# Three mixtures of experts in a transformer tower: expert weights multiplied in at the input, expert outputs summed in PSUM by two column tiles

## The chip, the cores and the metric

One core of a Trainium2 chip runs the whole program in one launch. The metric is the device time of one execution in microseconds (us), the median of several runs. All arithmetic of the mixtures is in float32, for which every product on TensorE appears in the trace as two records (two passes over the moving operand); a transpose appears as one.

## The reference, cut to what matters

The reference is a tower of four layers over 64 sequences of 256 tokens with 64 channels (16,384 rows). Each layer has an attention and a feed-forward part. Three of the feed-forward parts are mixtures of experts over rows x (64 values):

- f0 (layer 0): 16 experts, 64 to 128 to 64 with relu and biases b1, b2; softmax over the two largest gate logits; then a layer norm of x + mixture, and the result is added to the tower's h.
- f2 (layer 2): 8 experts, silu(x w1) * (x w3) with 170 hidden values, then w2; two experts for each row, no biases.
- f3 (layer 3): 8 experts, 64 to 256 to 64 with relu and biases; one expert for each row, with a capacity that is counted along all rows; then non-finite values are clamped.

For one row: `sum_e g[e] * (relu(x w1[e] + b1[e]) w2[e] + b2[e])`, with g[e] = 0 for the experts not chosen. The kernel computes all experts for all rows, and so g[e] may as well be multiplied in at another point: as g[e] >= 0, `g * relu(z) = relu(g * z)`, and in f2 `g * (silu(a) * b) = silu(a) * (g * b)`.

## The kernel before, in words

The rows are worked off in 32 groups of 512 (4 tiles of 128). Each of the three stages f0, f2, f3 is one run of `Mixture.run`, with a written order of work for TensorE, VectorE (DVE), ScalarE (ACT) and GpSimd (POOL); semaphores tie them together, and each engine works strictly in its written order.

For each group: VectorE normalises the rows (L242, f2: L243), TensorE transposes them (L281), ScalarE copies them to SBUF as `f_xT` (L294), duplicated on partitions 0 to 63 and 64 to 127. TensorE computes gate logits (`router`, L2506), VectorE chooses the experts in 17 to 21 small steps that each wait for the one before (`choose`, L2694 to L2759).

A *chunk* is 128 hidden values of an expert (f0 and f3 have 16 chunks in a group, f2 has 12). `hidden` (L2522) computes two chunks at a time: two products with 64 rows of weights each, one on the upper and one on the lower half of the array's rows, for 512 moving columns. ScalarE applies relu and bias (L2604), or silu in f2 (L2601), where VectorE multiplies with the second product (L2774). `outputs` (L2546, L2550) has the hidden values as stationary operand, a tile of 128 rows at a time, and w2 (64 columns) as the moving one. VectorE multiplies the outputs of an expert pair with the rows' weights (`weigh`, L2765), GpSimd adds them up (L2644, L2652), VectorE finishes (`final`). In f0 and f3 the biases b2 come in through a product with the transposed weights (L2574, L2578). `hidden` runs two or three pairs ahead of `outputs`, and does not depend on `choose`.

Of the kernel before, what the change touches and what calls it, by code (L numbers as in the profile page):

```python
# [37 lines left out]
    ("ident", P, 0), ("coef", 4 * C, 0), ("rank", 16, 0),  # L38
    ("a0_qk", 128, 0), ("a0_v", C, 0), ("a0_lnw", 2, 0), ("a0_qkb", 2, 0), ("a0_vb", C, 0), ("a0_bias", 4 * P, 0),
    ("a0_scale", 1, 0), ("a0_o", C, 0), ("a0_ob", C, 0), ("a0_g2", C, 0), ("a0_b2", C, 0),  # L40
    ("f0_gw", E0, 1), ("f0_gb", E0, 1), ("f0_w1", E0 // 2 * F0, 1), ("f0_b1", E0, 1), ("f0_w2", E0 * C, 1),
    ("f0_b2", GT * C, 1), ("f0_g", C, 1), ("f0_b", C, 1),
# [9 lines left out]
    ("f2_ln", 1, 6), ("f2_gw", E2, 6), ("f2_w1", 6 * P, 6), ("f2_w3", 6 * P, 6), ("f2_w2", 16 * C, 6),  # L52
    ("a3_q", C, 7), ("a3_k", C, 7), ("a3_v", C, 7), ("a3_mask", 4 * P, 7),
    ("f3_gw", E3, 8), ("f3_gb", E3, 8), ("f3_w1", E3 * P, 8), ("f3_b1", 2 * E3, 8), ("f3_w2", 2 * E3 * C, 8),
    ("f3_b2", GT * C, 8), ("tri", P, 8), ("ones", P, 8),
# [23 lines left out]
class Count:  # L79
# [11 lines left out]

    def close(self, groups, extra=0):
        self.base += self.credit + groups * self.per + extra
        self.per = self.credit = 0
# [14 lines left out]
class Core:  # L109


    def __init__(self, nc, ctx):
        self.nc, self.ctx = nc, ctx
        self.off, total, self.starts = image_offsets()
        self.h = ctx.enter_context(nc.sbuf_tensor("h", [P, TILES + 2 * GT, C], F32))
# [46 lines left out]
class Front:  # L162
# [4 lines left out]

    def __init__(self, K, kind, eps, dup=False, scale=None, bias=None, src=None, kept=None):
        self.K, self.kind, self.eps, self.dup = K, kind, eps, dup
# [93 lines left out]
    def finish(self, v, i):  # L263
# [3 lines left out]
        for j in range(GT):  # L267
            if self.dup:
                ins = self.last(K.xn[:, j, :, :], self.tile(j).to_broadcast([P, 2, C]), j)
            else:  # L270
                ins = self.last(K.xn[:, j, 0, :], self.tile(j), j)
# [2149 lines left out]
class Mixture:  # L2421
# [5 lines left out]
    def __init__(self, K, kind, load, front, E, NC, w1, w2, b1=None, w3=None, gw=None, gb=None, b2=None, kept=None):  # L2427
        self.K, self.kind, self.load, self.front, self.kept = K, kind, load, front, kept
        self.E, self.NC, self.w1, self.w2, self.b1, self.w3, self.gw, self.gb, self.b2 = E, NC, w1, w2, b1, w3, gw, gb, b2

    def run(self):
        K, nc, E, NC = self.K, self.K.nc, self.E, self.NC
        kind, front, kept, biased = self.kind, self.front, self.kept, self.b2 is not None
        gated = self.w3 is not None

        D, NP = E // 2, NC // 2
        per = NC // D
        LP, R = (3, 12) if gated else (2, 8)
# [803 lines left out]
```

## Time and profile before

| | us |
|---|---|
| median of 3 runs (8860.26 to 8866.12) | 8864.88 |
| the profiled execution | 8869.37 |
| its span from the first to the last instruction | 8867.5 |
| TensorE matmul busy in the span | 7555.6 (85%) |
| TensorE weight load busy | 5366.9 (61%) |
| VectorE busy | 5637.7 (64%) |
| ScalarE busy | 4245.7 (48%) |
| GpSimd busy | 2646.1 (30%) |
| mean granted clock of TensorE | 0.911 of full |

The mixtures lie at about 931 to 1777 us (f0), 6553 to 7483 us (f2) and 8004 to 8846 us (f3). The rest of the span is attention, which the change does not touch. In the rows below, the number behind a record's shape, such as x4, counts records; a line's busy time is the union of them.

### The profile page before, as it was taken

Reading aid. Unit: us, or ns where it says so; the run is one execution under the profiler, and the core shown is the slowest. Engines: PE = TensorE matmul, PEld = TensorE weight load, DVE = VectorE, ACT = ScalarE, POOL = GpSimd, SP = SyncE. Lnnn points to the kernel's source line nnn. Section 1 sums busy time; section 2 is a strip of 40 time slices with the busy share of each in tenths; the row PEclk is TensorE's granted clock in tenths of the full one; section 3 lists DMA queues with packets and bytes.
Section 4 is the critical chain, followed back from the end, with each engine's and each line's share of the span. In section 5 each row is a group of like instructions: output and inputs, shape, how many; then the busy total and the mean of one; then the engine's idle time right before and its main releaser. Section 6 shows DMA issues by size and latency. Waiting matters only on the chain. (4 is left out here: it accounts for less than half of the span.)

```text
span 8867.5 us, 159289 instructions
## 1 busy us (share of the span) xinstructions
PE 7555.6 (85%) x55632; PEld 5366.9 (61%) x55632; DVE 5637.7 (64%) x15123; ACT 4245.7 (48%) x11820; POOL 2646.1 (30%) x3117
## 2 busy tenths in 40 slices
PE   1777899999999999999855999967778888769998
PEld 0455677767776666666533666644445555447776
DVE  1556677756665677777665666677767776554554
ACT  0222344456665777777611888834433333223443
POOL 5111455533443000000043555434432222002222
PEclk9766999999999999999955999978889999779999
DMA  1000000000000000000000000000000000000000
GB/s 29 1 1 1 1 1 1 1 1 2 2 2 13 2 2 2 2 2 2 1 0 1 2 2 2 2 1 1 1 1 1 1 1 1 1 1 1 1 1 20
DMA packets 22974, 23.54 MB, mean 3 GB/s; under 512 B 20784, under 2 KB 20912, under 8 KB 21808
## 3 DMA queue, kind: packets, MB, share of 16 engines
q1 hardware_dynamic: 18096, 13.09, 0.5%
q8 instruction: 460, 7.54, 0.4%
q0 software_dynamic: 4096, 0.27, 0.1%
q14 instruction: 322, 2.64, 0.1%
HBM read 9.16 MB, written 4.19 MB: 2 GB/s over the span
## 5 line engine op out<-in xcount | busy, mean ns | idle before, releaser
L1357 DVE TENSOR_REDUCE negmax<-bank 128x2 f32<-128x512 f32 (+4 forms) x2176 | 1145.9, 573 | 593.7 <-PE bank L1331 562.2
L1416 POOL TENSOR_TENSOR probs<-probs,rden 128x512 f32<-128x512 f32 (+2 forms) x1408 | 1047.2, 770 | 1391.9 <-DVE rden L1366 1091.5
L2546 PEld LDWEIGHTS bank<-weights,f_hidden 128*128 128x128 f32 x10240 | 1236.0, 192 | 296.8 <-issue 291.1
L2546 PE MATMUL bank<-weights,f_hidden 128*128 128x64 f32 x10240 | 1309.1, 275 | 0.0
L2604 ACT ACTIVATE f_hidden<-bank,weights 128x512 f32<-128x512 f32 x1032 | 653.2, 684 | 970.0 <-PE bank L2522 970.0
L1387 ACT ACTIVATE probs<-bank,negmax 128x128 f32<-128x128 f32 (+1 forms) x2560 | 1050.7, 436 | 120.9 <-DVE negmax L1357 115.6
L2522 PE MATMUL bank<-f_xT,weights 64*128 64x512 f32 x3624 | 994.6, 641 | 99.5 <-DVE f_hidden L2774 51.9
L1340 PE MATMUL bank<-weights,probs 128*128 128x128 f32 x6912 | 999.8, 277 | 18.9 <-POOL probs L1416 14.7
L1340 PEld LDWEIGHTS bank<-weights,probs 128*128 128x128 f32 x6912 | 779.5, 142 | 316.9 <-issue 234.6
L1404 ACT ACTIVATE probsT<-bank 128x512 f32<-128x512 f32 (+2 forms) x960 | 543.2, 566 | 842.8 <-PE bank L1340 840.4
L2644 POOL TENSOR_TENSOR f_sum<-f_sum,f_weighted 128x512 f32<-128x512 f32 x416 | 526.6, 1266 | 1222.4 <-DVE f_weighted L2765 1217.6
L228 POOL TENSOR_SCALAR rwork<-mv 128x4 f32<-128x4 f32 x364 | 83.0, 228 | 2620.6 <-DVE mv L204 2556.9
L1404 DVE COPY probsT<-bank 128x512 f32<-128x512 f32 (+2 forms) x960 | 603.7, 629 | 251.4 <-PE bank L1340 240.5
L1389 ACT ACTIVATE probs<-bank,negmax 128x128 f32<-128x128 f32 (+1 forms) x2048 | 690.2, 456 | 12.6 <-DVE negmax L1357 10.8
L1387 ACT ACTIVATION_READ_ACCUMULATOR probs<-bank,negmax 128x1 f32 x2560 | 567.7, 222 | 0.0
L1325 PE MATMUL bank<-a_kT,a_qT 64*128 64x128 f32 (+1 forms) x4096 | 502.6, 342 | 8.3 <-ACT probs L1387 5.3
L2765 DVE TENSOR_TENSOR f_weighted<-bank,f_weights 128x512 f32<-128x512 f32 x512 | 352.0, 688 | 226.6 <-PE bank L2546 200.5
L2601 ACT ACTIVATE f_gate_part<-bank 128x512 f32<-128x512 f32 x390 | 211.7, 594 | 534.6 <-PE bank L2522 534.2
L1325 PEld LDWEIGHTS bank<-a_kT,a_qT 64*128 64x128 f32 x4096 | 376.1, 188 | 136.5 <-issue 68.4
L1331 PE MATMUL bank<-masks 128*128 128x128 bf16 (+2 forms) x2944 | 456.4, 267 | 0.0
L2522 PEld LDWEIGHTS bank<-f_xT,weights 64*128 64x128 f32 x3624 | 289.8, 186 | 272.2 <-DVE f_hidden L2774 103.9
L1325 PE MATMUL bank<-f_kT,f_qT 64*128 64x128 f32 (+1 forms) x4096 | 440.0, 344 | 2.1 <-ACT probs L1389 1.5
(335 smaller groups left out, 12783.2 us busy)
## 6 DMA issues: line engine op xcount, KB each, us to landing
out<-h SPq DMA_DIRECT2D x8, 512.0 KB, 6.7
turn_rows<-in_turns,ids POOLq DMA_INDIRECT x128, 2.3
weights<-in_image SPq DMA_DIRECT2D x1, 1296.0 KB, 8.3
weights<-in_image SPq DMA_DIRECT2D x1, 1284.5 KB, 14.6
weights<-in_image SPq DMA_DIRECT2D x1, 1240.0 KB, 9.0
masks_in<-in_masks SPq DMA_DIRECT2D x1, 960.0 KB, 4.8
weights<-in_image SPq DMA_DIRECT2D x1, 933.0 KB, 11.0
weights<-in_image SPq DMA_DIRECT2D x1, 714.5 KB, 6.3
```

The lines of the kernel that those rows point to most:

```text
L1325: ins = pe.matmul(b[:, c:c + w], lhsT, rhs, start=n == 0, stop=False, skip_group_check=True)
L1331: ins = pe.matmul(b[:, c:c + w], K.wb[:, 0, :], m, start=False, stop=True, skip_group_check=True)
L1340: ins = pe.transpose(K.bank[TURN_BANKS[k]][:, c:c + P], self.p[:, self.slot(u, t, self.RP), k, c:c + P], K.W("ident"))
L1357: ins = v.tensor_reduce(self.nm[:, t % 4, k, r:r + n], b[:, c:c + n * w].rearrange("p (a b) -> p a b", a=n), AX.X, ALU.max, negate=True)
L1387: ins = a.activation(self.p[:, s, k, x], b[:, x], ACT.Exp, bias=self.nm[:, t % 4, k, r:r + 1], accum_out=self.sums[:, s, k, r:r + 1])
L1389: ins = a.activation(self.p[:, s, k, x], b[:, x], ACT.Exp, bias=self.nm[:, t % 4, k, r:r + 1])
L1404: ins = eng.activation(self.pT[:, s, k, 0:n], src, ACT.Copy) if who == "act" else eng.tensor_copy(self.pT[:, s, k, 0:n], src)
L1416: ins = p.tensor_tensor(x, x, self.rd[:, s, k, r:r + n].rearrange("p (a b) -> p a b", b=1).to_broadcast([P, n, w]), ALU.mult)
L2522: return pe.matmul(out[:, :], w[r, (c // 2) * P:(c // 2 + 1) * P], xs[u][r, :], start=True, stop=True)
L2546: ins = pe.matmul(bank[:, at:at + C], hT[:, c % R, j * P:(j + 1) * P], self.w2[:, w * C:(w + 1) * C], start=(opens and j == 0 and e == 0) ...
L2604: a.activation(hT[:, c % R, :], z[:, :], ACT.Relu, bias=self.b1[:, c:c + 1]).then_inc(hr.sem, 1)
L2644: p.tensor_tensor(acc[:, u, :, :, :].rearrange("p a b c -> p (a b c)"), (acc[:, u, :, :, :] if m else first[:, :, :, :]).rearrange("p a b ...
```

## The change

The output side is turned round: w2 becomes the stationary operand (64 columns) and the hidden values the moving one (512 columns); the two chunks of a step go to the two column halves of the array and accumulate over all experts of the group in one PSUM bank. The expert weights are therefore multiplied in before: f0 and f3 multiply the transposed rows (so z = (g x) w1), f2 the input of the w3 product.

- New on TensorE: `turn_weights` (four transposes of the weights), `weight_rows` (a product with a 0/1 matrix that spreads two experts' weights of 512 rows over 128 partitions, contraction over 16 or 8), a product with b2 over 16 or 8, in f0 one that adds x (`f0_back`), and `gather` (four products that turn the sum back and fold its two halves).
- New on VectorE: `scale_rows` (128x512, one for each expert pair). New on ScalarE: `move_weights` (64x512), `move_out` (128x512), `move_total` (128x256). f2: GpSimd adds the kept rows to h.
- Gone: `weigh` and the additions on GpSimd, the output products by tiles, the bias operand of relu. b1 goes in through a constant row: the normalised rows keep 63 of 64 channels and a 1 (the 64 sum to zero), and `constant_row` rewrites w1 and the gate once ahead of f0 and of f3, in a block of its own.
- f2's two rest pieces of 42 hidden values for each expert pair become a step with 84 of 128 columns, and its w3 product contracts over 128 rows. `hidden` runs 2 steps ahead of `outputs` in f0 and f3, 1 step in f2. A step is two chunks: 8 in a group of f0 and f3, 6 in f2.

The core of the diff (new side; the loops give the written order of each engine):

```diff
+                def weight_rows(p):
+                    i, m = p // D, p % D
+                    r = 32 * (p % len(g_banks))
+                    gtr.reach(pe, i + 1)
+                    xgr.reach(pe, p + 1 - len(g_banks))
+                    pe.matmul(g_banks[p % len(g_banks)][:, :], choose_rows[r:r + E, m * P:(m + 1) * P], gT[r:r + E, i % 2, :],
+                              start=True, stop=True).then_inc(gps.sem, 1)
+                def hidden(t):
...
+                        if gated:
+                            gtd.reach(pe, c - 1)
...
+                            xgr.reach(pe, p + 1)
+                            hr.reach(pe, c - 3)
+                            pe.matmul(K.bank[c % 4][:, :], self.w1[r, s * P:(s + 1) * P], xg[r, p % 4, :], start=True,
+                                      stop=True).then_inc(hps.sem, 1)
...
+                def outputs(t):
...
+                        ins = pe.matmul(B5[C * k:C * k + C, :], self.w2[0:high(c), w * C:(w + 1) * C], hT[0:high(c), c % R, :],
+                                        start=s == 0 and (k == 1 or gated), stop=s == ST - 1, skip_group_check=True)
+                    ins.then_inc(eo.sem, 1)
...
+                for i in range(GROUPS):
+                    for s in range(ST):
+                        t = i * ST + s
...
+                        if s == {"f0": 4, "f3": 4, "f2": 2}[kind] and i + 1 < GROUPS:
+                            turn_weights(i + 1)
+                        if t + ahead < GROUPS * ST:
+                            hidden(t + ahead)
+                        outputs(t)
+                        if s == 1 and i:
+                            gather(i - 1)
+                        if s == 3 and kind == "f3" and i + 1 < GROUPS:
+                            places(i + 1)
...
+            def _(a):
...
+                for i in range(GROUPS):
+                    for s in range(ST):
+                        t = i * ST + s
+                        chunk(2 * t)
+                        if s == 0 and i:
+                            move_out(i - 1)
+                        if s == 2 and i:
+                            move_total(i - 1)
+                        chunk(2 * t + 1)
...
-                    v.tensor_tensor(prod[:, m % 2, :, :, :], K.bank[4 + m % 2][:, :].rearrange("p (j e c) -> p j e c", j=GT, e=2),
-                                    g[:, u, :, 2 * m:2 * m + 2].rearrange("p j (e c) -> p j e c", c=1).to_broadcast([P, GT, 2, C]), ALU.mult)\
+                    v.tensor_tensor(xg[:, p % 4, :], xs[i % 3][:, :], g_banks[p % len(g_banks)][:, :], ALU.mult).then_inc(xgr.sem, 1)
```

ScalarE, f0, one group before: relu of chunks (L2604), the exponentials of the gate (L2593), the copy of the transposed weights (L2622), the copy of the transposed rows (L294).

```order
L2604 ACTIVATE f_hidden<-bank,weights 128x512 [waits expert_out,hidden_in_psum] x6
L2593 ACTIVATE f_exps<-f_exps 128x64 [waits shifted]
L2604 ACTIVATE f_hidden<-bank,weights 128x512 [waits expert_out,hidden_in_psum] x6
L2622 ACTIVATE f_weightsT<-bank 128x128 [waits weightsT_in_psum]
L2604 ACTIVATE f_hidden<-bank,weights 128x512 [waits expert_out,hidden_in_psum] x4
L294 ACTIVATE f_xT<-bank 128x512 [waits xT_in_psum]
```

The same place in the changed kernel, from `move_weights` (L2677) of one group over the copy of the rows (L302) to `move_total` (L2697) of the next; relu is L2687, `move_out` L2692.

```order
L2677 ACTIVATE f_weightsT<-bank 64x512 [waits weightsT_in_psum]
L2687 ACTIVATE f_hidden<-bank 128x512 [waits outputs_done,hidden_in_psum] x4
L302 ACTIVATE f_xT<-bank 128x512 [waits xT_in_psum]
L2687 ACTIVATE f_hidden<-bank 128x512 [waits outputs_done,hidden_in_psum] x3
L2692 ACTIVATE f_outT<-bank 128x512 [waits mixture_in_psum,outputs_done]
L2687 ACTIVATE f_hidden<-bank 128x512 [waits outputs_done,hidden_in_psum] x3
L2673 ACTIVATE f_exps<-f_exps 128x64 [waits shifted]
L2687 ACTIVATE f_hidden<-bank 128x512 [waits outputs_done,hidden_in_psum]
L2697 ACTIVATE f_total<-bank 128x256 [waits mixture_in_psum]
```

The two new copies stand between the first and the second relu of a step (chunks 0 and 1, and 4 and 5): the second relu can't run before the copy has what it waits for.

TensorE, f0, the start of a group in the changed kernel: `hidden` is L2585, `outputs` L2615, the b2 product L2608, `f0_back` L2610, `weight_rows` L2568, `gather` L2625.

```order
L2615 MATMUL bank<-f_hidden,weights 64x512 [waits hidden_ready]
L2615 MATMUL bank<-f_hidden,weights 64x512
L2585 MATMUL bank<-f_rows,weights 128x512 [waits hidden_ready,rows_ready] x2
L2608 MATMUL bank<-f_weightsT,weights 64x512 [waits outT_ready]
L2610 MATMUL bank<-f_xT,weights 64x512
L2615 MATMUL bank<-f_hidden,weights 64x512 [waits hidden_ready]
L2615 MATMUL bank<-f_hidden,weights 64x512
L2568 MATMUL bank<-f_weightsT,f_choose 128x512 [waits rows_ready,weightsT_ready] x2
L2585 MATMUL bank<-f_rows,weights 128x512 [waits hidden_ready,rows_ready] x2
```

Before, the row of a `hidden` pair was followed by eight products of 64 columns (L2546), and only the first product of a pair waited; now both of a pair wait for a relu of their own.

TensorE, f2, from step 1 to step 2 of a group in the changed kernel: L2580 and L2596 are the w1 and w3 products of the step with 84 columns, L2600 the w3 product of other steps, L2559 `turn_weights`.

```order
L2580 MATMUL bank<-f_xT,weights 84x512 [waits gate_ready] x2
L2596 MATMUL bank<-f_rows,weights 84x512 [waits rows_ready,hidden_ready] x2
L2615 MATMUL bank<-f_hidden,weights 64x512 [waits hidden_ready]
L2625 MATMUL bank<-weights,f_outT 128x64 [waits outT_ready,total_ready]
L2625 MATMUL bank<-weights,f_outT 128x64 x3
L2568 MATMUL bank<-f_weightsT,f_choose 128x512 [waits rows_ready,weightsT_ready]
L2559 MATMUL bank<-weights,f_weights 64x128 [waits weights_ready,total_ready]
```

VectorE, f2, the end of `choose` for the next group in the changed kernel: L2860 multiplies the two hidden parts (`gates`), L2852 is `scale_rows`, L2787 writes the weights for which `turn_weights` waits.

```order
L2774 TENSOR_REDUCE f_work<-f_equal 128x4 [waits choice_vec]
L2860 TENSOR_TENSOR f_hidden<-f_gate_part,bank 84x512 [waits outputs_done,hidden_in_psum,gate_ready] x2
L2775 TENSOR_TENSOR f_second<-f_equal,f_work 128x32 [waits choice_vec]
L2782 TENSOR_TENSOR f_first<-f_first,f_second 128x32 [waits choice_vec]
L2819 TENSOR_TENSOR f_first<-f_first,f_logits 128x32 [waits choice_vec]
L2820 TENSOR_REDUCE f_sums<-f_first 128x4 [waits choice_vec]
L2821 TENSOR_SCALAR f_sums<-f_sums 128x4 [waits choice_vec]
L2852 TENSOR_TENSOR f_rows<-f_xT,bank 128x512 [waits xT_ready,hidden_in_psum,weight_rows_in_psum]
L2822 RECIPROCAL f_sums<-f_sums 128x4 [waits choice_vec]
L2787 TENSOR_TENSOR f_weights<-f_first,f_sums 128x4x8 [waits weightsT_in_psum,choice_vec]
L2787 TENSOR_TENSOR f_weights<-f_first,f_sums 128x4x8
```

`gather`, `weight_rows` and `turn_weights` now follow each other on TensorE, and on VectorE the weights for `turn_weights` stand behind the gates of the step with 84 columns (chunks 4 and 5) and behind a `scale_rows`.

## Rows read from the trace of the kernel before

**Rows 1.** TensorE, the transposes of the rows in two groups following, f0.

```profile
1282.27 0.41 PE L281 MATMUL bank<-weights,xn 128*128 128x128 f32 x2 [0.39 <-DVE xn L242]
1308.28 0.41 PE L281 MATMUL bank<-weights,xn 128*128 128x128 f32 x2 [0.38 <-DVE xn L242]
```

**Rows 2.** TensorE's longest pause in three groups of f2; transposes in f3.

```profile
6601.20 0.96 PE L2522 MATMUL bank<-f_xT,weights 64*128 64x512 f32 x2 [1.62 <-DVE f_hidden L2774]
6630.73 0.70 PE L2522 MATMUL bank<-f_xT,weights 64*128 64x512 f32 x2 [1.61 <-DVE f_hidden L2774]
6658.64 0.70 PE L2522 MATMUL bank<-f_xT,weights 64*128 64x512 f32 x2 [1.62 <-DVE f_hidden L2774]
...
8119.06 0.66 PE L281 MATMUL bank<-weights,xn 128*128 128x128 f32 x4
8145.06 0.66 PE L281 MATMUL bank<-weights,xn 128*128 128x128 f32 x4
```

**Rows 3.** TensorE in order of time, f0 (start us, us, what, shape, records).

```profile
1308.74 1.90 PE L2546 MATMUL bank<-weights,f_hidden 128*128 128x64 f32 x16
...
1311.53 0.96 PE L2506 MATMUL bank<-weights,f_xT 64*128 64x16 f32 x8
1312.42 2.00 PE L2546 MATMUL bank<-weights,f_hidden 128*128 128x64 f32 x16
...
1317.33 1.13 PE L2522 MATMUL bank<-f_xT,weights 64*128 64x512 f32 x4
1318.39 2.00 PE L2546 MATMUL bank<-weights,f_hidden 128*128 128x64 f32 x16
1320.32 1.13 PE L2522 MATMUL bank<-f_xT,weights 64*128 64x512 f32 x4
```

**Rows 4.** TensorE, 512 columns in the attention: full array, then four column tiles.

```profile
2954.55 1.02 PE L2012 MATMUL bank<-f_sxT,weights 128*128 128x512 f32 x2
2955.41 1.04 PE L1340 MATMUL bank<-weights,probs 128*128 128x128 f32 x8
...
2974.33 1.06 PE L2051 MATMUL bank<-probsT,f_values 128*32 128x512 f32 x8
2975.33 0.92 PE L1325 MATMUL bank<-f_kT,f_qT 64*128 64x256 f32 x6
```

**Rows 5.** TensorE in order of time, f2.

```profile
6624.53 1.99 PE L2522 MATMUL bank<-f_xT,weights 64*128 64x512 f32 x8
6626.45 0.66 PE L2546 MATMUL bank<-weights,f_hidden 128*128 128x64 f32 x4
```

**Rows 6.** ScalarE in order of time, and a TensorE row that waited.

```profile
1318.49 1.26 ACT L2604 ACTIVATE f_hidden<-bank,weights 128x512 f32<-128x512 f32 x2 [1.72 <-PE bank L2522]
...
6641.76 1.28 ACT L2601 ACT_TABLE_LOAD   x1
6643.06 1.08 ACT L2601 ACTIVATE f_gate_part<-bank 128x512 f32<-128x512 f32 x2
...
6644.19 1.99 PE L2522 MATMUL bank<-f_xT,weights 64*128 64x512 f32 x8 [1.38 <-ACT f_gate_part L2601]
```

**Rows 7.** A ScalarE copy in the attention (count | busy us, mean ns).

```profile
L3046 ACT ACTIVATE a_v_sb<-bank 128x256 f32<-128x256 f32 x32 | 12.3, 384 | 70.4 <-PE bank L3044 70.4
```

**Rows 8.** VectorE in order of time: f2's `choose`, then the end of f3's.

```profile
6643.69 1.28 DVE L2774 TENSOR_TENSOR f_hidden<-f_gate_part,bank 128x512 f32<-128x512 f32 x2 [1.41 <-ACT f_gate_part L2601]
6644.89 0.18 DVE L2731 TENSOR_TENSOR f_logits<-f_exps,f_sums 128x32 f32<-128x32 f32 x1
6645.11 0.19 DVE L2694 TENSOR_REDUCE f_top<-f_logits 128x4 f32<-128x32 f32 x1
...
8160.75 0.17 DVE L2754 COPY f_run<-f_run 128x8 f32<-128x8 f32 x1 [2.83 <-PE bank L2515]
8161.80 0.19 DVE L2759 TENSOR_TENSOR f_weights<-f_first,f_sums 128x32 f32<-128x32 f32 x1
```

**Rows 9.** Stretch of f2: busy us, granted clock (0.72), DMA share, GB/s.

```profile
6600.00:6606.00 6.00, 4.79 (x24) 3.35 (x24) 2.86 (x6) 1.75 (x3) 0.00 (x0) 0.72 0.01 4
```

More of the change, by code:

```diff
@@ L114, in __init__ @@
         self.off, total, self.starts = image_offsets()
+        self.image, self.unloaded = None, sum(c for _, c, g in IMAGE if g < LOADS)
         self.h = ctx.enter_context(nc.sbuf_tensor("h", [P, TILES + 2 * GT, C], F32))
@@ L2453, in run, with last_chunk, wide @@
+    def run(self):
+        K, nc, E = self.K, self.K.nc, self.E
+        kind, front, kept = self.kind, self.front, self.kept
+        gated, biased = kind == "f2", kind != "f2"
+        D = E // 2
+        ST = 6 if gated else 8
+        NC, R = 2 * ST, 8
+        if biased:
+            self.constant_row()
+        def last_chunk(p):
+            return {"f0": 2 * p + 2, "f3": 4 * p + 4, "f2": 6 * (p // 2) + 6}[kind]
+        def wide(s):
+            return gated and s % 3 == 2
         with ExitStack() as ctx:
@@ L2589, in _ @@
+                gather(GROUPS - 1)
             @block.scalar
@@ L2874, in _ @@
-                choose(0, 0, 1)
-                if kind == "f2":
-                    front.statistics(v, 1)
-                    for k in range(LP):
-                        gates(0, 0, 2 * k)
-                body(0, 0, None)
-                body(1, 1, 0)
-                turns(lambda i, u: body(i, u, i - 1), 2, GROUPS)
-                final(GROUPS - 1, 1, 0)
-                final(GROUPS - 1, 1, 1)
-            for c in counts:
-                c.close(GROUPS + (c in (lgr, vec, shf, exr, wr, cps, cntd)), ahead.get(c, 0))
@@ L2886, in run @@
-            front.close(ahead=1, normalised=0)
+                front.statistics(v, 1)
+                choose(0, 99)
+                front.normalise(v, 1)
+                for p in range({"f0": 3, "f3": 2, "f2": 2}[kind]):
+                    scale_rows(p)
+                front.statistics(v, 2)
+                for i in range(GROUPS):
+                    body(i)
+                final(GROUPS - 1, 0)
+                final(GROUPS - 1, 1)
+            pairs, chunks = D * GROUPS, NC * GROUPS
@@ new lines, in run @@
+            for c in (lgr, shf, exr, wr, gtp, gtr, otr, mps, tot, added):
+                c.base += GROUPS
+            clr.base += 1
+            for c, used in ((cps, kind == "f3"), (cntd, kind == "f3"), (mst, kind == "f0"), (mpl, kind == "f0"), (mrs, kind == "f0"),
+                            (keep, gated)):
+                c.base += GROUPS * used
+            for c in (gps, xgr):
+                c.base += pairs
+            for c in (hps, hr):
+                c.base += chunks
+            for c in (zps, gtd):
+                c.base += chunks * gated
```

597 lines of the change are left out of this document (316 added, 281 removed).

## The prediction

> **What bounds the kernel now.** I read the page first, for the shares: TensorE is busy 85% of the span, VectorE 64%, ScalarE 48%. A share over the span says nothing of a stage, so I read the order of time next, and looked for one thing: does the same event return at the same distance? In f0 the transposes of the rows start 26.01 us apart [rows 1], in f3 26.00 us [rows 2], and TensorE has hardly a pause in between: a pair of chunks is 1.06 us of `hidden` (1317.33 to 1318.39) and 1.93 us of `outputs` (to 1320.32), 2.99 us, eight times in a group, 23.9 of the 26.0 us [rows 3]. So f0 and f3 are bound by TensorE's own work. In f2 TensorE idles 1.6 and 1.4 us in each group [rows 2, 6]; two of three groups take 27.91 us and one takes 29.53, with a mean of 28.45 us. The longer group is one in which the clock fell for a while: 6 us around it have a mean granted clock of 0.72, a mix of 2.4 and 1.2 GHz [rows 9]; ahead of it stood the 1.62 us pause. Three groups, one of each kind, last 26.01 + 28.45 + 26.00 = 80.5 us, and 32 of them are 2575 of the 8867.5 us. The change must be judged by these three periods.
>
> **What a block on TensorE costs.** I count from one block's first record to the next block's, which takes in the filling and emptying of the array.
> `hidden`: 1.06 us [rows 3]. One pass of 512 columns on the full array takes 0.43 us (two in 2954.55 to 2955.41, 0.86) [rows 4]; so 0.2 of the 1.06 us is the first weight load, which nothing covers, and the wait until the array is empty at a change of tile shape.
> New `outputs`: two column tiles side by side, two passes of 512. The nearest row has four tiles of 32 columns: eight records from 2974.33 to 2975.33, 1.00 us [rows 4]. So column tiles do run side by side (one after the other they would take 3.4 us). With loads of 64 columns I take 1.04 us; bounds 1.00 and the 1.06 of `hidden`. This replaces 1.93 us.
> `weight_rows`: a pair on two tiles of 32 rows. No row shows such tiles; side by side as in `hidden` a pair is 1.06 us, one after the other it is 1.06 + 0.85 = 1.9. Four column tiles and two row halves overlap in the rows, so I take 1.06 for a pair. f2 has one bank for them and issues them singly: 1.06 each.
> The b2 product and `f0_back`: two passes, each in another tile shape, 1.00 us each. `gather`: eight records that load 128 columns, half of the sixteen in 1.93 us, 1.0. Router 0.9 (1311.53 to 1312.42) [rows 3] plus a change of shape, 1.0. A block of four transposes takes 0.46 us from 1308.28 to 1308.74 [rows 1, 3], and 0.6 with its changes of shape. Counting products (`places`, f3) 0.55 by the same step of 0.11 us for each record.
> f2: w1 and w3 pairs in the same tile shape are eight records in 1.92 us [rows 5]; the step with 84 columns has its w3 product on all 128 rows, four full passes, 1.06 + 4 x 0.43 + 0.2 = 2.98.
>
> **TensorE's work for a group, without waits.**
> f0: 8 x 1.06 + 8 x 1.04 + 4 x 1.06 (weight rows) + 2.0 (b2, x) + 1.2 (two sets of transposes) + 1.0 + 1.0 = 26.2 us, where it was 26.0.
> f3: 8 x 1.06 + 8 x 1.04 + 2 x 1.06 + 1.0 + 1.2 + 1.0 + 1.0 + 0.55 = 23.7 us, where it was 26.0.
> f2: 4 x 1.92 + 2 x 2.98 + 6 x 1.04 + 4 x 1.06 + 1.2 + 1.0 + 1.0 = 27.3 us, where it was 28.45 with pauses.
> The 0.9 us saved in each step is eaten by what is new. The changes of shape weigh here: f0 goes from 18 to about 26 blocks in a group, each with 0.2 us that no pass fills. The Trainium skill says the same of the cause: in TensorEngine Tiling (Key Properties), changing the tiling mode, not just the tile, drains TensorE. Without that 0.2 us, the f0 group would come to 21 us instead of 26.2.
>
> **The waits that the new order brings.** Both products of a `hidden` pair now wait for a relu each, and the new copies stand between two relus.
> (a) `move_out` waits for the last `outputs` of the previous group; relu of chunk 1 stands behind it, and the second product of the next `hidden` needs that relu. From the end of `outputs`: 0.10 us until ScalarE starts (block end 1318.39, relu 1318.49 [rows 3, 6]), 0.50 for the copy until the next may start, 0.59 for the relu (two such take 1.08 us), 0.05 until TensorE goes on (6644.14 to 6644.19 [rows 6]). Sum 1.24 us. In f0 and f2 nothing stands in between; in f3 a pair of `weight_rows` covers 1.06 of it, 0.2 is left.
> (b) `move_total` waits for `gather`, chunk 5 stands behind it: 0.10 + 0.3 (a copy of 256 columns lasts 0.38 alone [rows 7]) + 0.59 + 0.05 = 1.0 us in f0 and f3.
> (c) f2: the same chunk 5 goes on to VectorE. After `gather`: 1.0 us to the end of its silu, then the gate 0.60 (two take 1.28), five steps of `choose` at 0.22 (6644.89 to 6645.11 [rows 8]), `scale_rows` 0.60, two steps and the doubled weights 0.5, and 0.05 to `turn_weights`: 3.9 us, of which one `weight_rows` covers 1.06. Left: 2.8 us. Queued behind it on TensorE are `hidden` and `outputs`, so nothing runs.
> (d) f3: `turn_weights` stands directly behind `places`, whose counts go through five steps and the weights: 1.05 us (8160.75 to 8161.80 [rows 8]) + 0.3 for the doubled last one + 0.15 = 1.5 us.
> Other waits I found covered: f2's two table loads of 1.28 us [rows 6] are over before the second step's silu is wanted; in f0 `choose` is done 0.8 us before `turn_weights`; `scale_rows` has about 1 us to spare. If that cover were gone, each would cost its difference once in a group. GpSimd and VectorE lose work, and neither sets the end.
>
> **Sum.** f0 26.2 + 1.24 + 1.0 = 28.5 (+2.5); f2 27.3 + 1.24 + 2.8 = 31.4, with one drop of the clock in three groups as now (29.53 - 27.91 = 1.6 us, 0.5 for a group) 31.9 (+3.45); f3 23.7 + 0.2 + 1.0 + 1.5 = 26.35 (+0.35). Together 6.3 us, times 32: +202 us. The ends: before, `hidden` started ahead of `choose`; now it needs the weights, so the first group starts about 10 us later in f0 and f3, plus two blocks of `constant_row` at an estimated 7 us each (three products, three copies and two row transfers); against that the first groups lack the waits and the last ones compute nothing ahead (8 to 10 us a stage). Net I take -6 us. 8869 + 202 - 6 = 9065 us for the profiled execution; the median of the runs lay 4.5 us below it, so **9060 us**.
>
> **The rivals.**
> Likeliest (0.50): as summed; its own range is 9010 to 9110 us, with the blocks at their bounds and the waits within a quarter.
> Clock (0.15): a 1.6 us pause preceded a drop in one of three groups [rows 2, 9]. With pauses of 2.8 us in f2 and 1.5 us in f3 each group might have one: + 32 x (1.6 - 0.5) + 32 x 1.6 = 86, 9146 us. Against it: before, two pauses in each group gave a drop in a third of them only.
> Tiles of 32 rows one after the other (0.07): + 32 x (4 + 2) x 0.85 = 163, 9223 us. Above that or by another late engine (VectorE serves weights, rows and gates in one order): 0.05, about 9200.
> Waits half covered (0.10): -143, 8917 us. The place would be TensorE's queue: if the first product of the pair, which may go at once, were all that its successor needs; but the written order has the wait on both.
> Faster (0.11): the four waits aren't there, because the copies' data are ready before TensorE asks. This decides at (c) and (a): if ScalarE could run chunk 1's relu ahead of `move_out`, all 9.0 us of waits for a group triple go, -287, 8773 us. For it: the work without waits is 77.2 against 80.5 us. Against it: ScalarE's written order. The Trainium skill (TensorEngine Tiling, When to Use Tiling) recommends just this swap, the small side stationary with two column tiles; the gain it has in mind, up to twofold on the output products, is 1.93 against 1.04 us here, and lands in this case.
> No change within 0.2%, the difference that a measurement of this kernel can about tell (0.02).
>
> So the chances are: faster 0.11, the same 0.02, slower 0.87. The range that leaves out 2 in 10 reaches down to the half covered waits and up past the clock case: 8915 to 9160 us.
>
> **What would show it.** Period of `hidden` in a group: 28.5, 31.9 and 26.35 us. `outputs` blocks of 1.04 us with two tiles 0.04 us apart; `weight_rows` pairs of 1.06. Idle time of TensorE put down to ScalarE's hidden at the start of a group and behind `gather`; to VectorE's weights ahead of `turn_weights` in f2 and f3. If the periods of f0 or f3 lie under 26 us, the waits were misread; if `weight_rows` pairs take 1.9 us, the tiles; if the granted clock falls in f3, the clock case holds. Wrong altogether would be a sum in which blocks overlap that I have set one behind the other.

## The result, and the profile after

The changed kernel takes 9295.26 us (median of 4 runs, 9290.52 to 9304.26) beside 8864.58 us for the kernel before: a ratio of 1.049 with a 95% interval of 1.047 to 1.051. It is slower, as forecast, but by 430 us where I forecast 195, and outside my range (8915 to 9160 us).

I read the same things as before: first whether the same event returns at the same distance. VectorE's and GpSimd's shares fell and TensorE's clock line has more 8s. From the page (busy shares, then the granted clock in tenths, 40 slices of the span of 9302.4 us):

```profile
PE 7920.4 (85%) x49292; PEld 4502.6 (48%) x49292; DVE 5262.7 (57%) x15050; ACT 4235.8 (46%) x12022; POOL 1915.8 (21%) x2494
...
PEclk9766788889999999999956999888888888778999
```

The transposes of the rows, TensorE in order of time: three of f0, three of f2 and three of f3 (they answer to [rows 1, 2]).

```profile
1482.87 0.66 PE L289 MATMUL bank<-weights,xn 128*128 128x128 f32 x4
1521.92 0.66 PE L289 MATMUL bank<-weights,xn 128*128 128x128 f32 x4
1550.27 0.65 PE L289 MATMUL bank<-weights,xn 128*128 128x128 f32 x4
...
7087.58 0.66 PE L289 MATMUL bank<-weights,xn 128*128 128x128 f32 x4
7119.91 0.66 PE L289 MATMUL bank<-weights,xn 128*128 128x128 f32 x4
7156.14 0.66 PE L289 MATMUL bank<-weights,xn 128*128 128x128 f32 x4
...
8678.97 0.66 PE L289 MATMUL bank<-weights,xn 128*128 128x128 f32 x4
8705.28 0.66 PE L289 MATMUL bank<-weights,xn 128*128 128x128 f32 x4
8733.18 0.66 PE L289 MATMUL bank<-weights,xn 128*128 128x128 f32 x4
```

In f0 one group lasts 39.05 us and the next 28.35, with the same instructions. f3 changes between 26.31 and 27.90 us. A distance that changes while the order of work does not made me look at the clock. Windows over most of each stage (us, busy us of the engines, granted clock, DMA share, GB/s) show f0, f2 and f3 at 0.84, 0.88 and 0.96:

```profile
1030.00:1950.00 920.00, 913.93 (x2992) 278.20 (x2992) 384.78 (x1511) 283.13 (x582) 73.75 (x110) 0.84 0.00 1
6855.00:7810.00 955.00, 875.94 (x2910) 300.46 (x2910) 461.99 (x1341) 323.23 (x532) 54.37 (x83) 0.88 0.00 1
8435.00:9199.00 764.00, 718.08 (x2860) 243.15 (x2856) 308.71 (x1255) 285.60 (x590) 34.15 (x54) 0.96 0.00 1
```

f0's 0.84 is no even slowness, but stretches at 1.2 GHz. The group of 39.05 us in three windows; in the middle one, 24 us long, the clock is at half:

```profile
1486.00:1493.00 7.00, 6.78 (x24) 2.06 (x23) 3.11 (x11) 2.69 (x6) 1.04 (x1) 1.00 0.00 0
1493.00:1517.00 24.00, 24.00 (x53) 7.20 (x54) 6.53 (x27) 3.69 (x8) 1.50 (x2) 0.51 0.00 0
1517.00:1525.00 8.00, 8.00 (x36) 2.34 (x32) 4.35 (x17) 4.04 (x8) 0.23 (x1) 0.98 0.01 2
```

What TensorE did just before and at the fall (1493.35 us), in order of time (start us, us, what, part of the array, records):

```profile
1488.63 1.08 PE L2615 MATMUL bank<-f_hidden,weights 128*64 128x512 f32 x4
1489.64 1.12 PE L2585 MATMUL bank<-f_rows,weights 64*128 64x512 f32 x2
1490.99 1.09 PE L2585 MATMUL bank<-f_rows,weights 64*128 64x512 f32 x2 [0.23 <-ACT f_hidden L2687]
1492.02 1.07 PE L2608 MATMUL bank<-f_weightsT,weights 16*64 16x512 f32 x2
1493.01 1.67 PE L2610 MATMUL bank<-f_xT,weights 64*64 64x512 f32 x2
1494.61 1.98 PE L2615 MATMUL bank<-f_hidden,weights 128*64 128x512 f32 x4
```

The two products of a `hidden` pair run apart instead of side by side, because of wait (a); then come the b2 product on 16 rows and 64 columns and `f0_back` on 64 by 64. From 1489.64 to 1494.0 us the array had little to do. All 23 falls that begin in f0 from its third group on do so here, 7.3 to 8.7 us after the start of the group's gate products. The page counts this stretch as busy; the wait shows only as 0.23 us, because the first product's record covers the rest. One reads it from the starts: 2.38 us for a pair (1489.64 to 1492.02), where an undisturbed pair takes 1.06.

The groups of each stage, from the trace (mean distance of the gate products over 30 groups; time at the low clock in such a group; the distance of a group without a fall, in f2, where every group has one, a line through the groups):

| | f0 | f2 | f3 |
|---|---|---|---|
| forecast, mean | 28.5 | 31.9 | 26.35 |
| forecast at full clock | 28.5 | 31.4 | 26.35 |
| measured at full clock | 28.35 | 31.3 | 26.31 |
| measured, mean | 33.34 | 34.12 | 27.52 |
| us at the low clock in it | 11.1 | 8.1 | 2.6 |

At full clock the forecast was right within 0.15 us in f0 and f3. In f2 the line is rough: in experiment 1, where three groups of f2 have no fall, the line (29.24) lies 0.3 us above them (28.94), so f2 at full clock may be nearer to 31.0 and the forecast some 0.4 us too high (an estimate). The low clock adds 5.0, 2.8 and 1.2 us: 9.0 us for three groups, where I had put 0.5. Some 0.2 us of the means of f0 and f3 is the start of the stage, not a fall inside it: in f0 the first of the 30 groups has 12.2 us at the low clock.

### The profile page after: what moved, and what is told of

Read it like the earlier page. It is cut to its first block and busy times, and to the rows that moved or that the text cites. A ratio compares the mean times of both kernels' runs of the same rounds, so it can differ in the third digit from the quotient of the medians.

```text
span 9302.4 us, 147442 instructions
## 1 busy us (share of the span) xinstructions
PE 7920.4 (85%) x49292; PEld 4502.6 (48%) x49292; DVE 5262.7 (57%) x15050; ACT 4235.8 (46%) x12022; POOL 1915.8 (21%) x2494
## 5 line engine op out<-in xcount | busy, mean ns | idle before, releaser
L2852 DVE TENSOR_TENSOR f_rows<-f_xT,bank 128x512 f32<-128x512 f32 x512 | 349.2, 683 | 913.8 <-PE bank L2568 912.6
L2615 PE MATMUL bank<-f_hidden,weights 128*64 128x512 f32 (+1 forms) x2816 | 841.4, 680 | 0.0
L2585 PE MATMUL bank<-f_rows,weights 64*128 64x512 f32 x2048 | 759.4, 708 | 7.8 <-ACT f_hidden L2687 7.0
L2687 ACT ACTIVATE f_hidden<-bank 128x512 f32<-128x512 f32 x1024 | 540.0, 604 | 59.2 <-PE bank L2585 59.2
L2860 DVE TENSOR_TENSOR f_hidden<-f_gate_part,bank 128x512 f32<-128x512 f32 (+1 forms) x384 | 254.7, 684 | 391.6 <-ACT f_gate_part L2683 294.1
L2615 PEld LDWEIGHTS bank<-f_hidden,weights 128*64 128x64 f32 (+1 forms) x2816 | 149.9, 145 | 616.8 <-issue 464.4
L2568 PE MATMUL bank<-f_weightsT,f_choose 16*128 16x512 f32 (+1 forms) x1024 | 397.4, 713 | 1.7 <-DVE f_rows L2852 1.7
L2683 ACT ACTIVATE f_gate_part<-bank 128x512 f32<-128x512 f32 (+1 forms) x384 | 214.2, 592 | 390.8 <-PE bank L2580 390.5
```

The costliest lines, as they stand in the source:

```text
L2568: pe.matmul(g_banks[p % len(g_banks)][:, :], choose_rows[r:r + E, m * P:(m + 1) * P], gT[r:r + E, i % 2, :], start=True, stop=True).then_i ...
L2585: pe.matmul(K.bank[c % 4][:, :], self.w1[r, s * P:(s + 1) * P], xg[r, p % 4, :], start=True, stop=True).then_inc(hps.sem, 1)
L2615: ins = pe.matmul(B5[C * k:C * k + C, :], self.w2[0:high(c), w * C:(w + 1) * C], hT[0:high(c), c % R, :], start=s == 0 and (k == 1 or gate ...
L2687: a.activation(hT[:, c % R, :], K.bank[c % 4][:, :], ACT.Relu).then_inc(hr.sem, 1)
```

## Experiments

Eleven kernels. The stages are independent of each other, so some carry one edit in each stage; then the period of each stage is what counts. "Full" is a group without a fall, "mean" the mean over 30 groups, a "fall" a change to the low clock inside a stage; the changed kernel has 23 of them in f0. What makes the clock fall is tested in f0 alone.

**1. The two copies later (waits a and b).**

```diff
                         chunk(2 * t)
+                        chunk(2 * t + 1)
                         if s == 0 and i:
                             move_out(i - 1)
                         if s == 2 and i:
                             move_total(i - 1)
-                        chunk(2 * t + 1)
```

> Edit: ScalarE does move_out and move_total behind the second relu (or silu) of the step, not between the two; in all three mixtures. At full clock the changed kernel's groups last 28.4 (f0), 31.3 (f2) and 26.4 us (f3), and the low clock adds 4.9, 2.8 and 1.2 us. Both theories say that waits (a) and (b) go: f0 28.4 to 26.1, f2 31.3 to 30.0, f3 26.4 to 25.2 us at full clock. Theory PAUSE (the clock falls because TensorE stands still or works with half a pair for over a microsecond): in f0 the falls go with the waits, 26.1 us throughout, while f2 and f3 keep theirs, since the waits for the weights remain: 9295 - 32 x 4.8 - 32 x 4.9 = about 8985 us. Theory NARROW (the clock falls because of products that use a small part of the array: b2 with 16 by 64, f0_back with 64 by 64, weight rows with 16 or 8 rows): the falls stay in f0, 26.1 + about 4.9 = 31 us, and the kernel takes 9295 - 154 = about 9140 us.

Measured 8971.42 us, ratio to before 1.011 (1.010 to 1.013). f0: full 25.95, mean 26.45, clock 0.99. f2: full 28.94, mean 30.81. f3: full 24.98, mean 27.00. In f0 the falls all but went with the wait (5 short ones are left of 23), although the narrow products stayed: PAUSE holds here, NARROW does not. f2 lost 2.0 to 2.3 us at full clock where 1.3 were expected, since `move_total` also stands in the chain of wait (c) (experiment 7). f3 did not keep its falls as they were: 4.3 us of a group at the low clock, where it was 2.6.

**2. Narrow products apart, waits (c) and (d) gone.** In f0 b2 at step 3 and `f0_back` at step 6; in f2 and f3 one number each:

```diff
-                        if s == {"f0": 4, "f3": 4, "f2": 2}[kind] and i + 1 < GROUPS:
+                        if s == {"f0": 4, "f3": 4, "f2": 3}[kind] and i + 1 < GROUPS:
                             turn_weights(i + 1)
...
-                        if s == 3 and kind == "f3" and i + 1 < GROUPS:
+                        if s == 2 and kind == "f3" and i + 1 < GROUPS:
                             places(i + 1)
```

> Three edits, each in a stage of its own, read by period. f0: the b2 product goes from the group's step 0 to step 3 and f0_back to step 6, waits (a) and (b) stay. f2: turn_weights and move_weights one step later (3), which takes away wait (c). f3: places at step 2 instead of 3, which takes away wait (d). Theory PAUSE: f0 stays at about 33.3 us with its falls behind wait (a); f2 at 31.3 - 2.8 = 28.5 us with hardly a fall, f3 24.9 us with none: 9295 - 32 x (5.6 + 2.7) = about 9030 us. Theory NARROW: f0 without falls, 28.6 us; f2 28.5 + 2.8 = 31.3, f3 24.9 + 1.2 = 26.1 us: 9295 - 32 x (4.7 + 2.8 + 1.4) = about 9010 us; the totals lie close, the periods of the stages tell them apart.

Measured 8957.05 us, 1.012 (1.009 to 1.014). f0: full 28.35, mean 28.75: both waits are still there in full, and 5 short falls are left of 23. That speaks against PAUSE as worded. f2: full 28.14, mean 29.40; f3: full 24.63 (1.68 less, wait (d)), mean 25.12. So in f0 the wait alone (2) and the narrow products alone (1) each go with 5 falls of 3.4 us; the two next to each other went with 23 of 6.8 to 23.9 us.

**3. More work in the wait.**

```diff
                             hr.reach(pe, c - 3)
+                            if kind == "f0" and k == 0 and s == 2 and i:
+                                pe.matmul(K.bank[c % 4][:, :], self.w1[:, 0:P], self.w1[:, 0:512], start=True, stop=True)
                             pe.matmul(K.bank[c % 4][:, :], self.w1[r, s * P:(s + 1) * P], xg[r, p % 4, :], start=True,
```

> Edit: only in f0, ahead of the hidden pair that waits at move_out, one product more of 128 x 128 with 512 columns (two passes, 0.86 us and a change of shape), whose result the pair's own product overwrites. It adds work on the full array where TensorE waits 1.3 us. Theory PAUSE: the falls in f0 go, 28.4 us in each group, and the kernel is faster for the added work: 9295 - 32 x 4.9 = about 9140 us. Theory NARROW: the narrow products behind it stay, so do the falls: 33.3 us, no change in time, 9295 us. If the added product isn't hidden at all: 1.1 us more for each group, about 9330 us.

Measured 9163.05 us, 1.034 (1.032 to 1.036), so 132 us less than the changed kernel for 31 products more. f0: full 28.35 as before (the added block lies wholly in the wait), mean 28.57, two falls. The period at full clock is that of the changed kernel, so a shift of the work in time is not what took the falls away. TensorE, f0, in order of time: the added block (L2586) and the pair behind it; then the window over f0, clock 1.00.

```profile
1327.48 1.12 PE L2586 MATMUL bank<-weights 128*128 128x512 f32 x2
1328.54 1.38 PE L2587 MATMUL bank<-f_rows,weights 64*128 64x512 f32 x4
```

```profile
1060.00:1780.00 720.00, 720.00 (x2790) 231.07 (x2788) 354.19 (x1393) 256.45 (x532) 68.89 (x103) 1.00 0.00 1
```

**4. All four waits away.** The edits of 1, and of 2 for f2 and f3.

> Edit: the copies behind the second relu in all three mixtures, turn_weights and move_weights of f2 one step later, places of f3 one step earlier; nothing else. The four waits of the sum go: at full clock f0 26.1, f2 27.3, f3 23.7 us. Theory PAUSE: no falls either, 9295 - 32 x (7.2 + 6.8 + 3.8) = about 8725 us, faster than the kernel before (8865). Theory NARROW: the low clock still adds some 4.9, 2.8 and 1.2 us: about 9010 us, slower than the kernel before.

Measured 8793.91 us, 0.9922 (0.9905 to 0.9938): faster than the kernel before. f0: full 25.95, mean 26.17; f2: 27.61 and 28.33; f3: 23.29 and 23.86. f0 has no fall left; its 0.2 us is the start of the stage. (The nearly equal kernel of 8 has 5 short ones, so none and five are not to be told apart.) Beside the periods of before (26.01, 28.45, 26.00) the change as such brings 2.1 us in f3 and next to nothing in f0 and f2. In f2 the edit also uncovered a wait: the exponentials of `choose` and the table load behind them (1.28 us) stand ahead of the silu of step 1, which is now wanted earlier, and TensorE loses 0.7 us to it (7007.67 to 7010.47 for two blocks that take 1.05 and 1.02 where nothing is late).

```profile
7008.96 1.57 PE L2580 MATMUL bank<-f_xT,weights 64*84 64x512 f32 x4 [0.17 <-ACT f_gate_part L2683]
```

```profile
7007.02 1.28 ACT L2683 ACT_TABLE_LOAD   x1
```

**5. Narrow work without a wait.** The kernel of 1, and in f0:

```diff
-                            pe.matmul(B5[0:C, :], self.b2, gT[0:E, i % 2, :], start=True, stop=False, skip_group_check=True)
+                            for _ in range(3 if kind == "f0" else 1):
+                                pe.matmul(B5[0:C, :], self.b2, gT[0:E, i % 2, :], start=True, stop=False, skip_group_check=True)
```

> The kernel with the copies behind the second relu, and in f0 the b2 product (16 rows by 64 columns of the array) three times instead of once, one behind the other, each starting the sum anew: two narrow products more at the place where wait (a) stood, and no wait. Without them f0's groups last 25.95 us, 26.45 with the few falls. Each product adds 0.86 to 1.0 us. Theory SPARSE (the clock falls when a stretch has little for the array, whether by standing still or by narrow products; runs so far: with the wait and the narrow products together it falls in two of three groups, with either alone hardly ever): falls come back, 27.8 to 28.0 us at full clock and some 31 to 33 us in the mean, 8971 + 32 x 5.5 = about 9150 us. Theory STANDSTILL (a pause is needed as well): 27.8 to 28.0 us and few falls, 8971 + 32 x 2 = about 9035 us.

Measured 9167.68 us, 1.034 (1.032 to 1.036). f0: 27.67 in the three groups without a fall, mean 32.52, 10.3 us of it at the low clock. The clock falls in each of the last 26 of the 30 groups, and TensorE never stands still there.

**6. The control: the same time, the whole array.** The kernel of 1, with the added line of 3 run twice where it stood in 3, ahead of the `hidden` pair (in 5 the added products stand behind that pair):

> The control to the run with three b2 products: the kernel with the copies later, and in f0 two more products at the same place and of the same length, but on all 128 x 128 of the array (their results are overwritten by the pair behind them). Theory SPARSE: nothing but the filling of the array differs, so no falls: 26.0 + 1.7 + 0.2 = 27.9 us in nearly every group where the run with narrow products took 32.5 in the mean; 8971 + 32 x 1.5 = about 9020 us. Rival: added length alone, which shifts the group against whatever the clock follows, brings the falls: 32 us, about 9165 us.

Measured 9028.57 us, 1.019 (1.017 to 1.020). f0: full 27.86, mean 28.11. The stretch of 5 and the window over f0, clock 0.83:

```profile
1333.87 2.78 PE L2609 MATMUL bank<-f_weightsT,weights 16*64 16x512 f32 x6
1336.59 1.07 PE L2611 MATMUL bank<-f_xT,weights 64*64 64x512 f32 x2
```

```profile
1060.00:1860.00 800.00, 800.00 (x2736) 245.43 (x2732) 342.81 (x1346) 248.42 (x513) 65.71 (x98) 0.83 0.00 1
```

The same of the control, clock 1.00:

```profile
1316.10 1.99 PE L2587 MATMUL bank<-weights 128*128 128x512 f32 x4
1318.02 1.13 PE L2588 MATMUL bank<-f_rows,weights 64*128 64x512 f32 x4
```

```profile
1060.00:1760.00 700.00, 700.00 (x2802) 224.56 (x2800) 349.58 (x1377) 255.59 (x526) 66.94 (x100) 1.00 0.00 1
```

TensorE is busy for the whole of both windows, and the periods at full clock lie 0.2 us apart. In the control it also does the b2 product and `f0_back` once each. What differs is how much of the array the added products use, and their place by one block; 4.4 us for each group hang on it. Taken with 1 to 3, this bears out the theory SPARSE for f0: a stretch with little for the array brings the fall, whether TensorE waits in it or does narrow products. Whether it is the few rows (16) or the small area (16 by 64) that counts, no run separates.

**7. One copy in each stage.** In f0 only `move_out` behind the second relu; in f2 and f3 only `move_total`.

> The changed kernel with one copy moved in each stage, read by period. f0: only move_out behind the second relu, which takes wait (a), 1.3 us, but leaves (b). If (a) beside the b2 product and f0_back makes the clock fall, the falls go and the group takes 28.4 - 1.3 = 27.1 us; if (b) takes part, falls remain (29 us or more). f3: only move_total, which takes (b) alone: 26.4 - 1.1 = 25.3 us at full clock, the falls behind wait (d) stay. f2: only move_total: by the chain that the prediction gave for (c) the silu of chunk 5 no longer waits for gather, so most of the 2.8 us go: 31.3 to 29.0 us; if (c) is set by choose on VectorE and not by that silu, 31.3 us stay. In total about 9295 - 32 x (6.2 + 2.5 + 1.1) = about 8980 us.

Measured 9050.17 us, 1.021 (1.019 to 1.022). f0: full 27.04, mean 27.27: wait (a) costs 1.31 us, it is the one beside the narrow products, and without it two falls are left though (b) remains. f3: full 25.23: wait (b) costs 1.08 us; its mean of 27.18 is only 0.34 less, as its time at the low clock grew from 2.6 to 4.1 us. f2: 29.7 by the line, 1.6 less instead of the 2.3 expected: behind `gather`'s copy the end of `choose` is the next to be late. TensorE still waits 1.29 us for the weights, where it was 2.74.

**8. Two narrow products in two column tiles.** The kernel of 4, with b2 in f0 written to the other 64 columns, beside `f0_back`:

```diff
-                            pe.matmul(B5[0:C, :], self.b2, gT[0:E, i % 2, :], start=True, stop=False, skip_group_check=True)
+                            r = C if kind == "f0" else 0
+                            pe.matmul(B5[r:r + C, :], self.b2, gT[0:E, i % 2, :], start=True, stop=False, skip_group_check=True)
```

> The kernel without the four waits (8794 us), and in f0 the b2 product goes to the second column tile, beside f0_back in the first: rows 0 to 15 by columns 64 to 127 and rows 0 to 63 by columns 0 to 63. If the two run side by side, as the two output products of a step do, the group loses one product of 0.86 to 1.0 us: 25.95 to 25.0 us, 8794 - 30 = about 8764 us. If they share rows and so go one after the other: no change.

Measured 8793.22 us, 0.991 (0.990 to 0.993); beside the kernel of 4, no change. f0: full 25.95, not a hundredth less, mean 26.44. They run one after the other, 1.00 us each (the outputs follow at 1515.97):

```profile
1513.97 1.07 PE L2609 MATMUL bank<-f_weightsT,weights 16*64 16x512 f32 x2
1514.97 1.07 PE L2611 MATMUL bank<-f_xT,weights 64*64 64x512 f32 x2
```

That the two share rows and a bank is not enough to explain it: so do the output products, which run side by side (1.01 us for both). But these have the same shape, and the two here have 16 and 64 rows. The Trainium skill, TensorEngine Tiling (Key Properties), says that a change of tiling mode, not just of the tile, drains the engine; the rows agree. No run gives the two the same number of rows.

**9. What the two column tiles are worth.** The kernel of 4, and in f0 both output products of a step in the first column tile (`gather` then turns back 64 rows):

> The kernel without the four waits, and in f0 both output products of a step go to the first column tile, one after the other, instead of side by side; gather turns back 64 rows instead of 128. What two column tiles are worth: a step's block grows from 1.01 by the 0.86 us of two more passes, eight times, 26.0 + 6.9 = 32.9 us at full clock, 8794 + 32 x 6.9 = about 9015 us, if half an array in use is enough for the clock. Rival: output products on half of the array are sparse work too and the clock falls in most groups: 36 us or more, over 9110 us. Rival: the products overlapped less than I read, 30 us.

Measured 9000.41 us, 1.016 (1.014 to 1.017). f0: full 32.61, mean 32.87, clock 1.00; the block of outputs takes 1.87 us (1300.18 to 1302.05 in its trace) where it was 1.01. Two column tiles save 0.86 us in each step, 6.7 us in a group, and products on 128 rows and 64 columns one after the other brought no more low clock than in 4 (0.5 us for a group, 0.4 there).

**10. Fewer changes of tile shape.** The kernel of 8; in f0 and f3 a loop over pairs of steps:

```diff
+                    for u in (t + 2, t + 3):
+                        if u < GROUPS * ST:
+                            hidden(u)
...
+                    for p in range(*made):
+                        if p < D * GROUPS:
+                            weight_rows(p)
+                    outputs(t)
+                    outputs(t + 1)
```

> The kernel before this one, and in f0 and f3 TensorE takes two steps at a time: four hidden products, then the weight rows, then four output products, so a group has about 8 changes of tile shape less, in f3 and f0. With 0.1 to 0.2 us for a change the f0 group goes from 25.0 to about 23.8, the f3 group from 23.3 to 22.2 us: 8764 - 32 x 2.3 = about 8690 us. Rival: relu of four chunks (about 2.0 us) or the scaled rows come late for the next block, and the waits eat it: about 8764 us or more. Rival: a change costs nothing when the products around it wait for nothing: 8764 us.

Measured 8822.56 us, 0.995 (0.993 to 0.996): 29 us more than the kernel of 8. f0: full 24.49 (1.46 less for 8 changes less: 0.18 us each, if the whole saving is theirs), mean 25.30. f3: full 23.21, hardly less, mean 25.95 with 5.6 us at the low clock. There relu is late for the next block (the rival), and wait, weight rows on 8 rows and the b2 product stand together, which fits SPARSE but was not taken apart:

```profile
8320.84 1.58 PE L2585 MATMUL bank<-f_rows,weights 64*128 64x512 f32 x4 [0.61 <-ACT f_hidden L2715]
8322.35 1.30 PE L2568 MATMUL bank<-f_weightsT,f_choose 8*128 8x512 f32 x4
8323.58 1.97 PE L2609 MATMUL bank<-f_weightsT,weights 8*64 8x512 f32 x2
```

**11. The parts that held.** f2 and f3 of 4, f0 by two steps, its b2 product in step 2 and `f0_back` in step 6.

> The best of the parts so far: f2 and f3 as in the kernel without the four waits; f0 by two steps at a time (four hidden products, two pairs of weight rows, four output products), with the b2 product in the group's step 2 and f0_back in its step 6, so that no stretch is sparse. f0 24.5 us at full clock (it was 24.49 by two steps with both products together, 25.3 in the mean) and nearly without falls, 24.7; f2 28.3, f3 23.85: 8794 - 32 x 1.6 = about 8742 us. Rival: the falls in f0 come from another place (the change to two steps), 25.3 us as before: about 8765 us.

Measured 8741.99 us, 0.987 (0.985 to 0.988), the fastest. f0: full 24.49, mean 24.82; f2 28.37, f3 23.80. The window over f0 of its trace:

```profile
1060.00:1660.00 600.00, 600.00 (x2647) 220.40 (x2646) 350.31 (x1355) 260.00 (x516) 66.02 (x98) 1.00 0.00 1
```

## Why the prediction was wrong, point by point

**Blocks: right.** TensorE in f0 at full clock: outputs, one pair alone at its wait (a), then b2, `f0_back`, outputs, weight rows, a pair, outputs, `gather`, and a pair at wait (b). They answer to [rows 3, 4].

```profile
1527.68 1.08 PE L2615 MATMUL bank<-f_hidden,weights 128*64 128x512 f32 x4
1528.69 1.12 PE L2585 MATMUL bank<-f_rows,weights 64*128 64x512 f32 x2
1530.04 1.09 PE L2585 MATMUL bank<-f_rows,weights 64*128 64x512 f32 x2 [0.22 <-ACT f_hidden L2687]
1531.06 1.07 PE L2608 MATMUL bank<-f_weightsT,weights 16*64 16x512 f32 x2
1532.06 1.07 PE L2610 MATMUL bank<-f_xT,weights 64*64 64x512 f32 x2
1533.06 1.08 PE L2615 MATMUL bank<-f_hidden,weights 128*64 128x512 f32 x4
1534.07 1.13 PE L2568 MATMUL bank<-f_weightsT,f_choose 16*128 16x512 f32 x4
1535.13 1.13 PE L2585 MATMUL bank<-f_rows,weights 64*128 64x512 f32 x4
1536.18 1.08 PE L2615 MATMUL bank<-f_hidden,weights 128*64 128x512 f32 x4
1537.19 1.10 PE L2625 MATMUL bank<-weights,f_outT 128*128 128x64 f32 x8
1538.23 2.22 PE L2585 MATMUL bank<-f_rows,weights 64*128 64x512 f32 x4
1540.38 1.08 PE L2615 MATMUL bank<-f_hidden,weights 128*64 128x512 f32 x4
```

Outputs take 1.01 us (forecast 1.04), a pair of weight rows 1.06 (1.06: the rival of tiles of 32 rows one after the other is out), b2 and `f0_back` 1.00 (1.00), `gather` 1.04 (1.0). Without waits a group takes 25.95, 27.61 and 23.29 us in experiment 4; forecast 26.2, 27.3 and 23.7. In f2 0.7 us of it is the new wait, so its blocks come to some 26.9 us, 0.4 less than forecast.

**Waits: right.** (a) in f0 2.37 - 1.06 = 1.31 us (1.24), (b) 2.15 - 1.06 = 1.09 us (1.0), both again from experiment 7. (a) in f2: the four products take 3.16 us (6893.30 to 6896.46) instead of 1.92, 1.24 us more (1.24). (c) and (d) stand as idle time ahead of `turn_weights`, 2.74 us (2.8) in f2 and 1.64 us (1.5) in f3:

```profile
7147.12 1.03 PE L2559 MATMUL bank<-weights,f_weights 128*64 128x128 f32 x4 [2.74 <-DVE f_weights L2787]
...
8699.55 0.60 PE L2559 MATMUL bank<-weights,f_weights 128*64 128x128 f32 x4 [1.64 <-DVE f_weights L2787]
```

ScalarE at wait (a) shows the chain as forecast: `move_out` starts 0.12 us after `hidden` has, behind the last outputs, and relu of chunk 1 starts half a microsecond later ([rows 6, 7] had to serve for it):

```profile
1528.81 0.60 ACT L2692 ACTIVATE f_outT<-bank 128x512 f32<-128x512 f32 x1 [4.13 <-PE bank L2615]
1529.30 1.57 ACT L2687 ACTIVATE f_hidden<-bank 128x512 f32<-128x512 f32 x3
```

All four could be removed (experiment 4), since what the copies and the transposes feed is not wanted at once. In f0 and f3 nothing took their place; in f2 the table loads did, which the prediction called covered: they were, but only as long as wait (a) held TensorE back.

**Ends: off by some 24 us, half of it elsewhere.** 32 groups at the measured means are 3039 us, before 2575: +465. The span grew by 435, so all that lies outside these groups gave back 30 us, not 6. Not all of it is ends: from attention to attention the stages grew by 235 us (f0), 164 (f2) and 48 (f3), where the means give 235, 181 and 49. So some 18 us were given back in f2. Another 9 us lie in layer 1's feed-forward, which the change does not touch and which the rest of the span has besides attention: 474.3 us before (4393.8 to 4868.1, granted clock 0.55), 464.9 after (4627.7 to 5092.6, clock 0.59). Why its clock was higher there, no run shows; in the other runs this stretch takes 463 to 471 us. `constant_row` lasts 6.5 us in f0, from its first product to VectorE's next work (estimate 7); the other ends I did not trace.

```profile
923.86 3.38 PE L2449 MATMUL bank<-weights 128*128 128x512 f32 x4 [5.87 <-PEq L1022]
...
930.37 1.61 DVE L2960 COPY f_choose<-weights 16x1024 f32<-16x1024 f32 x2 [2.32 <-PEq L2444]
```

**The clock: here it failed.** The step of the sum that failed was "with one drop of the clock in three groups as now", 0.5 us for a group of f2 and nothing for f0 and f3. Measured: 5.0, 2.8 and 1.2 us, together 8.5 us more than forecast for three groups, 272 us over 32. That is more than the whole miss of 235 us; the ends and what lies outside the groups (24 us) and the cheaper periods at full clock (9 us) gave nearly all the rest back. My rival for the clock (0.15, 9146 us) looked for the falls only in f2 and f3, behind the longest pauses, and priced each at 1.6 us. But the worst stage was f0, whose pause of 1.3 us is the shortest of the three places, because two narrow products stand right behind it; and there a fall lasts up to 24 us, not a few. [Rows 9] showed that one fall exists and what stood ahead of it; I read it as "pauses" and did not ask how much of the array my new products would use, though I had priced the 16 by 64 one myself.

The Trainium skill, TensorE: Matmul & The Clock Gate (HAM oscillation), tells of a clock that falls again and again behind gaps in which TensorE stands idle. The measurement goes further: in experiment 5 there is no gap in f0, and the clock falls in each of the last 26 of 30 groups. By a rule that counts idle time alone, 5 and its control 6 would have taken nearly the same time; they differ by 139 us.

**Rivals.** "Faster" (0.11) named the right place, ScalarE's order, but the waits were there; with them gone (experiment 4) the kernel is faster by 70 us where the rival said 92: the blocks came out 0.35 us cheaper for three groups, and the low clock that is left takes 1.5 us back, where the rival had 0.5. "Late VectorE" shows only as the rest of wait (c) in experiment 7.

**Open.** The cause is shown for f0's 5.0 us. In f2 and f3 most of the low clock went with waits (c) and (d) (experiment 2: 3.0 and 1.1 us for a group instead of 8.1 and 2.6), but whether the products beside these waits have a part in it as in f0 was not tested. Why f3 has more low clock when its waits (a) and (b) go (4.3 us instead of 2.6, experiment 1), I did not separate. The 8 falls left in f2 in experiment 4 all begin 3.1 to 3.4 us after the start of the gate products (8 columns), behind these and a weight-row product on 8 rows; that would fit SPARSE, but no run varies it.

## What to carry to other kernels

Price a new product on TensorE twice: by its time, and by how much of the array it uses; then look at what stands beside it, for a short wait and a narrow product that do little apart can halve the clock together. Where a stage's period varies with the same instructions in it, look at the granted clock first, then at the work of the few microseconds ahead of the fall; moving a narrow product, or even adding work on the whole array in a wait, can be worth more than the wait itself. In an engine's written order, a copy that waits for the end of another engine's block belongs behind the work that is already ready.

## What the runs showed of the hardware

- Granted clock: TensorE busy without a pause on 16 by 64 and 64 by 64 products fell to 1.2 GHz in each of the last 26 of 30 groups (experiment 5); with products on the whole array added instead it stayed at 2.4 GHz but for two falls of 3.4 us in the stage (6). A microsecond at the low clock cost 0.45 us where the fall was long (f0, 10.7 us for 23.9) and 0.47 where it was short (f3, 1.6 for 3.4); in f2, where waits lie in the low stretches, about 0.35 (2.8 for 8.1).
- Tiles of the same shape run side by side: two of 64 columns in 1.01 us instead of 1.87, two of 16 rows in 1.06 us. Two of different shape (16 and 64 rows) in different columns did not (8).
- A change of tile shape cost about 0.18 us in f0, an estimate from the whole saving of 1.46 us for 8 changes (10).
